# Relation messages as three passes of rounded weight halves, and residual rows gathered straight into the result tile

## The edit

- The E jobs of MSG become split jobs too: VectorE makes hT_b for them, and their product is three fp32r passes with `w_a` and `w_b`. ScalarE rounds `w_sb` into `w_a` in four parts in steps 2 and 3, GpSimd subtracts for `w_b`. The weights load earlier, the destination list later.
- The copy of a finished message from PSUM moves from VectorE to ScalarE, two jobs later.
- All the one-hot lanes of SORT are made by GpSimd (a quarter was VectorE's), and the types of the tiles are counted across partitions and turned by TensorE.
- The residual rows of AGG are gathered into `orow`, where the result is then formed: two blocks per MSG step from the sixth on, eight in BRIDGE, the others in AGG; messages are gathered seven steps ahead instead of four.

```diff
-ASLOTS, ATILES = 4, 4
+ASLOTS, ATILES = 7, 4
...
+AHEAD0, AHEAD = 5, 2
...
-                halves = pair in SPLIT[st.kind] if is_dense else st.kind == AGG
+                halves = pair in SPLIT[st.kind] if is_dense else True
...
-        def lanes_on_dve(c):
-            return c % 4 == 3
-
         def last_edge(st):
             return max(j.e for j in st.jobs if not j.dense) + 1
 
         def edge_x(st, q):
-            return gs[:, st.gx + 2 * q:st.gx + 2 * q + 2, :]
-
-        def stores_in(slots):
-
-            return [(u, 16 * sum(1 for i in range(MSTEPS) if i % MSLOTS == u)) for u in slots]
+            if st.kind == MSG:
+                return gs[:, st.gx + 2 * q:st.gx + 2 * q + 2, :]
+            b = st.nth * ATILES + 2 * q
+            return orow[:, b:b + 2, :]
...
-            load_list(rowd_i, dst, P + 1, s_ldst)
-            for s in range(5, XRING):
-                load_x(s)
             for k in range(KC):
                 sp.dma_start(w_sb[:, k * R * F:(k + 1) * R * F].rearrange("p (r o) -> p r o", r=R),
                              W[:, k * P:(k + 1) * P, :].rearrange("r p o -> p r o")).then_inc(s_w, 16)
+            for s in range(5, XRING):
+                load_x(s)
+            load_list(rowd_i, dst, P + 1, s_ldst)
...
+            for c in range(WPARTS):
+                pool.wait_ge(s_rounded, c + 1)
+                part = slice(c * WPART, (c + 1) * WPART)
+                G.tensor_tensor(w_b[:, part], w_sb[:, part], w_a[:, part].bitcast(F32), ALU.subtract).then_inc(s_halved, 1)
+
             pool.wait_ge(s_cols, 1)
             for b in range(BLOCKS):
-                if not lanes_on_dve(b // BATCH):
-                    wait(pool, s_perm, b + 1 - RING)
-                    G.tensor_scalar(lanes[:, b % RING, :], iota_f[:, :], coll[:, b:b + 1], None,
-                                    ALU.is_equal).then_inc(s_lane, 1)
+                wait(pool, s_perm, b + 1 - RING)
+                G.tensor_scalar(lanes[:, b % RING, :], iota_f[:, :], coll[:, b:b + 1], None,
+                                ALU.is_equal).then_inc(s_lane, 1)
 
             def gather_x(st):
-                into = g_in if st.kind == MSG else a_in
-                first = 0 if st.kind == MSG else TILES
-                for k in range(st.edge_tiles):
-                    c = first + st.nth * st.edge_tiles + k
+                for k in range(MTILES):
+                    c = st.nth * MTILES + k
                     G.indirect_dma_start(
                         out=gs[:, st.gx + k, :], out_offset=None, in_=x[:, :],
-                        in_offset=bass.IndirectOffsetOnAxis(ap=gidx[:, c:c + 1], axis=0)).then_inc(into[st.slot], 16)
+                        in_offset=bass.IndirectOffsetOnAxis(ap=gidx[:, c:c + 1], axis=0)).then_inc(g_in[st.slot], 16)
+
+            def gather_block(b):
+
+                G.indirect_dma_start(
+                    out=orow[:, b, :], out_offset=None, in_=x[:, :],
+                    in_offset=bass.IndirectOffsetOnAxis(ap=gidx[:, TILES + b:TILES + b + 1], axis=0)
+                ).then_inc(a_in[b // ATILES], 16)
 
             def gather_m(st):
                 for k in range(ATILES):
@@ -423,26 +445,35 @@
                 st = pl.step(s)
                 wait(pool, m_out[st.slot], 16 * st.turn)
                 gather_x(st)
-
-
-            pool.wait_ge(s_turned, 3)
-            for t, under in enumerate(((3,), (4,), (), (0,))):
-                for u, count in stores_in(under):
-                    pool.wait_ge(m_out[u], count)
-                pool.sem_inc(fetches, 1)
-                gather_x(pl.step(AGG0 + t))
-            for u, count in stores_in((1, 2)):
-                pool.wait_ge(m_out[u], count)
+                if st.nth == AHEAD0 - 1:
+                    pool.wait_ge(s_turned, 3)
+                    pool.wait_ge(s_halved, WPARTS)
+                    pool.sem_inc(fetches, 1)
+                if st.nth >= AHEAD0:
+                    for b in range(AHEAD * (st.nth - AHEAD0), min(AHEAD * (st.nth + 1 - AHEAD0), free_after_sort)):
+                        gather_block(b)
+            fetched = min(AHEAD * (MSTEPS - AHEAD0), free_after_sort)
+            pool.wait_ge(fin_e, last_edge(pl.step(BRIDGE0 - 1)))
+            pool.wait_ge(s_need, 1)
+            pool.wait_ge(s_weights, 1)
+            pool.sem_inc(fetches, 1)
+            for b in range(fetched, min(fetched + 2 * ATILES, BLOCKS)):
+                gather_block(b)
+            fetched = min(fetched + 2 * ATILES, BLOCKS)
+            for u in range(MSLOTS):
+                pool.wait_ge(m_out[u], 16 * sum(1 for i in range(MSTEPS) if i % MSLOTS == u))
             pool.sem_inc(fetches, 1)
             for t in range(ASLOTS):
                 gather_m(pl.step(AGG0 + t))
-            for s in range(AGG0, ROOT0 - ASLOTS):
-                pool.wait_ge(fin_e, last_edge(pl.step(s)))
-                pool.sem_inc(fetches, 1)
-                gather_x(pl.step(s + ASLOTS))
-                gather_m(pl.step(s + ASLOTS))
-
-            pool.wait_ge(s_need, 1)
...
+            def take_message(j):
+                if j and not j.dense and not j.agg:
+                    act.wait_ge(prods, j.n + 1)
+                    A.activation(edge_x(j.step, j.pair), psO[j.n % PSLOTS][:, :, :], ACT.Copy).then_inc(fin_e, 1)
+
+            def round_weights(c):
+                if c == 0:
+                    act.wait_ge(s_w, 16 * KC)
+                A.activation(w_a[:, c * WPART:(c + 1) * WPART], w_sb[:, c * WPART:(c + 1) * WPART],
+                             ACT.Copy).then_inc(s_rounded, 1)
...
+                    take_message(pl.job(j.n - 2))
                     if pl.job(j.n + 2):
                         norm(pl.job(j.n + 2))
+                    if 2 <= st.s < 4:
+                        round_weights(2 * (st.s - 2) + i)
...
-                        landed = g_in[st.slot] if st.kind == MSG else a_in[st.slot]
-                        dve.wait_ge(landed, 16 * st.edge_tiles * (st.turn + 1))
+                        if st.kind == MSG:
+                            dve.wait_ge(g_in[st.slot], 16 * MTILES * (st.turn + 1))
+                        else:
+                            dve.wait_ge(a_in[st.nth], 16 * ATILES)
...
-                    if lanes_on_dve(c):
...
-                qb = iota_f[0:1, 0:TILES].rearrange("a (r q) -> a r q", r=1).broadcast_to([1, R - 1, TILES])
-                eb = total[0:1, 3, 0:R - 1].rearrange("a (r q) -> a r q", q=1).broadcast_to([1, R - 1, TILES])
-                link(V.tensor_tensor(begun[:, :, :], qb, eb, ALU.is_ge))
-                link(V.tensor_reduce(tile_type[:, :], begun[:, :, :].rearrange("a r q -> a q r"), AX_X, ALU.add))
+                dve.wait_ge(s_line, 1)
+                link(V.tensor_copy(line_f[:, :], line_i[:, :]))
+                link(V.tensor_scalar(begun[:, :], total[:, 3, 0:R - 1], line_f[:, 0:1], None, ALU.is_le))
+                to_pe(V.tensor_reduce(tile_col[:, :], begun[:, :], AX_X, ALU.add))
 
             def pack_types():
+                from_pe()
+                link(V.tensor_copy(tile_type[:, :], psP[0:1, 0:TILES]))
...
-                elif st.kind == MSG:
-                    dve.wait_ge(prods, j.n + 1)
-                    V.tensor_copy(edge_x(st, j.pair), psO[v][:, :, :]).then_inc(fin_e, 1)
                 else:
                     if j.tile + 2 < BLOCKS:
                         dve.wait_ge(carry, j.tile + 3)
                     else:
                         dve.wait_ge(joins, BLOCKS)
-                    n = min(2, pl.FULL - j.tile)
-                    V.scalar_tensor_tensor(out=orow[:, j.tile:j.tile + n, :], in0=psO[v][:, 0:n, :], scalar=0.0,
-                                           in1=edge_x(st, j.pair)[:, 0:n, :], op0=ALU.max, op1=ALU.add).then_inc(fin_e, 1)
...
-                        if j.dense or st.kind == MSG:
+                        if j.dense:
...
-                    for t in range(2):
-                        r = types_now[2 * j.pair + t]
-                        for k in range(KC):
-                            ins = MM(psO[v][:, t, :], hT[u][:, t * KC + k, :], w_sb[:, bass.ds(r * F + k * R * F, F)],
-                                     start=(k == 0), stop=(k == KC - 1))
+                    for i, (left, right) in enumerate(((hT_a, w_a), (hT_a, w_b), (hT_b, w_a))):
+                        if i == 2:
+                            pe.wait_ge(hb_ready, j.k + 1)
+                        for t in range(2):
+                            r = types_now[2 * j.pair + t]
+                            for k in range(KC):
+                                ins = MM(psO[v][:, t, :], left[u][:, t * KC + k, :], right[:, bass.ds(r * F + k * R * F, F)],
+                                         start=(i == 0 and t == 0 and k == 0), stop=(i == 2 and t == 1 and k == KC - 1),
+                                         skip_group_check=True)
```

More of the change, by code:

```diff
@@ L34 @@
 PRE_STEPS, LINK_STEPS, BRIDGE_STEPS = 4, 6, 4
-GTILES = 34
-AGG_X = (18, 22, 26, 0)
-AGG_M = (4, 8, 12, 30)
```

(62 more changed lines are left out.)

## The program it belongs to

```python
h = jnp.maximum(_layernorm(x, axis=-1), 0.0)
# _L0_gnn_ref(h, W, W_root, bias, edge_index, edge_type), R = 8, FIN = FOUT = 256
src, dst = (edge_index[0], edge_index[1])
seg = dst * r + edge_type
sums = jax.ops.segment_sum(x[src], seg, num_segments=n * r)
cnt = jax.ops.segment_sum(jnp.ones_like(src, dtype=x.dtype), seg, num_segments=n * r)
mean = (sums / jnp.maximum(cnt, 1.0)[:, None]).reshape(n, r, fin)
out = jnp.einsum('nri,rio->no', mean, W) + x @ W_root + bias
return jax.nn.relu(out)
# and the result: x = x + that
```

## The kernel as it stood

| | us |
|---|---|
| median of 3 runs (lowest to highest) | 762.99 (761.23 to 763.77) |
| the profiled execution's own time | 762.09 |
| its span in the profile | 760.3 |

### Profiler output for the unedited kernel

The page is one execution under the profiler, slowest core; times in us unless marked ns, Lnnn a source line. Parts: engine busy times, 40 slices in busy tenths (PEclk is TensorE's granted clock), DMA queues, the critical chain, the costliest instruction groups (busy, mean ns, idle before and its releaser), DMA issues.

```text
span 760.3 us, 16022 instructions
## 1 busy us (share of the span) xinstructions
PE 712.4 (94%) x5177; PEld 667.2 (88%) x5177; DVE 646.7 (85%) x1393; ACT 518.2 (68%) x1100; POOL 445.4 (59%) x503
## 2 busy tenths in 40 slices
PE   4899998999899899999999999999999999999990
PEld 3699998899888788998999999999999999999990
DVE  6999989778878888769888888888888889999980
ACT  4555556777667567767677777777777788888860
POOL 1097437455545544435477777777777777766321
PEclk9999999999999999999999999999999999999995
DMA  6844458767767668869566777767777779999741
GB/s 225 295 158 150 166 208 306 260 219 229 250 196 231 214 211 199 275 219 323 204 241 232 225 231 243 231 226 240 242 238 217 245 245 347 332 332 331 264 163 50
DMA packets 68327, 178.88 MB, mean 235 GB/s; under 512 B 10429, under 2 KB 26968, under 8 KB 68246
## 3 DMA queue, kind: packets, MB, share of 16 engines
q1 hardware_dynamic: 48294, 125.26, 47.2%
q0 software_dynamic: 19536, 51.79, 22.5%
q10 hardware_dynamic: 416, 0.79, 0.3%
HBM read 100.82 MB, written 78.56 MB: 236 GB/s over the span
## 4 chain that ended last, share of the span: by engine, by line
PE 81%; DVE 12%; issue 2%; DMA 1%; ACT 1%; POOL 0%; SPq 0%; POOLq 0%; ACTq 0%; DVEq 0%
PE psO L961 42%; PE psT L925 14%; PE psO L946 10%; PE psO L950 6%; PE psO L974 6%; DVE raw L550 4%; PE psR L914 3%; DVE xr L787 2%; DVE hT_b L779 1%; DMA xr<-in_x_dram 1%; ACT hT_a L488 1%; DVE back L701 1%; DMA out_dram<-xr 0%; DVE gs L791 0%; DVE rank L592 0%
## 5 line engine op out<-in xcount | busy, mean ns | idle before, releaser
L410 POOL DMA_INDIRECT gs<-in_x_dram,gidx x208 | 204.5, 983 | 152.3 <-issue 69.6
L480 ACT ACTIVATE h<-xr,nmean,rstd 128x256 f32<-128x256 f32 x392 | 212.4, 590 | 49.6 <-DVE nmean L560 49.6
L925 PE MATMUL psT<-ident,h 128*128 128x128 f32 x1200 | 181.6, 274 | 10.9 <-ACT h L480 10.4
L961 PE MATMUL psO<-wr_a,hT_a 128*128 128x256 f32 x912 | 187.7, 328 | 0.0
L779 DVE TENSOR_TENSOR hT_b<-psT,hT_a 128x512 fp32r<-128x512 f32 x228 | 155.8, 683 | 28.8 <-ACT hT_a L488 28.7
L925 PEld LDWEIGHTS psT<-ident,h 128*128 128x128 f32 x1200 | 145.1, 142 | 27.9 <-issue 10.3
L787 DVE SCALAR_TENSOR_TENSOR xr<-psO,xr 128x512 f32<-128x512 f32 x196 | 134.1, 684 | 27.0 <-PE psO L961 26.8
L961 PE MATMUL psO<-wr_a,hT_b 128*128 128x256 f32 x912 | 147.0, 283 | 4.9 <-DVE hT_b L779 4.8
L961 PEld LDWEIGHTS psO<-wr_a,hT_a 128*128 128x128 f32 x912 | 140.8, 190 | 8.3
L961 PE MATMUL psO<-wr_b,hT_a 128*128 128x256 f32 x912 | 145.8, 282 | 0.0
L488 ACT ACTIVATE hT_a<-psT 128x512 fp32r<-128x512 f32 x228 | 132.9, 583 | 17.1 <-PE psT L925 14.0
(11 more groups left out here) (161 smaller groups left out, 603.4 us busy)
## 6 DMA issues: line engine op xcount, KB each, us to landing
out_dram<-xr SPq DMA_DIRECT2D x98, 512.0 KB, 3.3
xr<-in_x_dram SPq DMA_DIRECT2D x97, 512.0 KB, 5.8
msgs<-gs SPq DMA_DIRECT2D x18, 768.0 KB, 4.4
smat<-dsts SPq DMA_DIRECT2D x25, 256.0 KB, 4.8
gs<-in_x_dram,gidx POOLq DMA_INDIRECT x208, 3.9
w_sb<-in_L_gnn_W_dram SPq DMA_DIRECT2D x2, 1024.0 KB, 12.0
gs<-msgs,midx POOLq DMA_INDIRECT x100
out_dram<-orow,oidx POOLq DMA_INDIRECT x99
```

The source lines that it names most:

```text
L410: G.indirect_dma_start(out=gs[:, st.gx + k, :], out_offset=None, in_=x[:, :], in_offset=bass.IndirectOffsetOnAxis(ap=gidx[:, c:c + 1], axi ...
L480: ins = A.activation(h[j.n % 2][:, c, :], rows1, ACT.Relu, scale=rstd[u][:, t:t + 1], bias=nmean[u][:, t:t + 1])
L925: ins = nc.tensor.transpose(psT[j.n % 2][:, t * KC + k, :], h[j.n % 2][:, t, k * P:(k + 1) * P], ident[:, :])
L961: ins = MM(psO[v][:, t, :], left[u][:, t * KC + k, :], right[:, k, :], start=False, stop=(not j.agg and i == len(terms) - 1 and t == 1 and ...
```

## A guess before measuring

The prediction took TensorE to bound the kernel in MSG and AGG. From 763 us it took 12 for MSG and 1 for LINK, with 0 for row fetching and AGG, giving 750 us, between 742 and 766.

## Measured

New time over old: 1.0138, so slower.

The changed kernel takes 772.82 us (median of 4 runs, 770.63 to 774.47); the kernel before, beside it, 762.11 us. The ratio is 1.0138 with a 95% interval of 1.0103 to 1.0172: slower by about 10.7 us, where 750 us had been forecast.

A forecast was written before the change was run, and what follows sets the result against it.

The forecast's parts named there:

- The 12 us that MSG was to give in return: MSG: net gain of about 12 us, from 17 us saved on edge jobs with 5 us put on stalls.
- The step that failed: MSG edge jobs: three fp32r passes take 1.42 us instead of 1.73, saving 0.31 us for each of 54, 17 us.
- priced it by VectorE's sum of work per step: MSG, eight steps with a task over 2 us: VectorE's work makes about 11 to 11.7 us, TensorE would need 9.9.
- The rival of the forecast: MSG edge jobs: run-time weight addresses cost 0.05 us more per matmul, 32 us for 648; time 780 us; chance of slower 0.12.
- The 5 us that the forecast set aside for stalls: MSG: 5 us lost because TensorE needs VectorE's subtraction before each third pass, sometimes right behind a long task.
- The gathers were said to have room: Fetching of rows: it has room, so the change there was counted as 0 us.
- The lanes of SORT on GpSimd alone: SORT: 25 more lanes at about 0.59 us bring GpSimd from 39.1 to 54 us, which fits; relieving VectorE gives nothing.
- the 174 expected: ScalarE in MSG: 54 more copies of about 0.58 us, 31 us on top of 142.4; full but not over.

## Afterwards

### Why the forecast failed

The change was forecast to bring 762 to 750 us and it took 772.8 us, 10.7 us more than before. **The kernel became slower mainly because GpSimd's subtraction for the weights' lower half held up VectorE on the critical path before SORT: 9.2 of the 12.4 us between the two spans had come in by the end of SORT, and without the subtraction the kernel took 5.2 us less. The 12 us that MSG was to give in return did not come (MSG took 2.7 us more), because a chain through VectorE's tasks and ScalarE, and no longer TensorE's matmuls alone, sets most of its steps once the edge products are shorter.** Point by point; "the repaired kernel" is the changed one with zero in place of the weights' lower half, so without the subtraction, and with GpSimd's wait for the destination columns two steps later:

- *The step that failed: 0.31 us for each of 54 edge jobs, 17 us, all on the path.* The saving of one product is real: three fp32r passes take 1.43 us where the fp32 product took 1.73. But TensorE's busy time in MSG fell by 6.0 us only (196.1 to 190.1), and its idle time grew by more. In the repaired kernel, which took 764.2 us, MSG still took 203.5 us against 203.7 before.
- *Why it lay off the path.* In eight of the 18 steps a task of VectorE of 2 us or more stands in a chain that leads from the end of a dense product through VectorE's add, statistics, the task (2.3 us for a scan), the last statistics, ScalarE's standard deviation (0.3) and hT_a (0.6) to the next product. TensorE's edge jobs of that time run in the chain's shadow, whatever they cost. The forecast saw the task, but priced it by VectorE's sum of work per step. It is latency: VectorE waited 32.7 us in MSG of the repaired kernel, and with fp32 edges and VectorE busy in 131.1 of 209.1 us, such steps still took about 12 us. With the long parts of the tasks cut out (14.3 us of VectorE's work), the kernel before gained 6.5 us, the repaired one 13.3 us, and only then the three passes were ahead, 750.9 against 754.9 us.
- *The other steps gained little too.* From first edge product to first edge product, the eight long steps took 11.2 to 13.0 us before and 11.5 to 13.7 us in the repaired kernel, and steps with a short task 10.7 to 11.0 us before and 10.4 to 11.1 us repaired: in MSG's first steps the chain that ended last now leads from step to step through ScalarE and mostly VectorE, where before it ran through TensorE alone. Just the last two whole steps, which have no task, fell from 10.7 to 9.7 us.
- *The middle edge job.* In 13 of the 18 steps the middle one of the three edge products takes 0.45 to 0.58 us longer than the others, 6.5 us together. ScalarE's new message copy makes its hT_a land about half a microsecond later, TensorE's wait for hT_a stands ahead of its arithmetic for the run-time weight addresses, and the first weight load comes 0.33 us after hT_a instead of 0.6 us or more. With fp32 edges and ScalarE's copies kept, eight middle products were slow as well, by 0.22 to 0.32 us; before the change one was, by 0.1. This was read from the traces; no run moved the copy or the address arithmetic. The rival of the forecast, run-time addresses that cost more than the matmuls, had the right place, but a far smaller size than 0.05 us for each of 648 matmuls.
- *The 5 us that the forecast set aside for stalls* were too few by a little: TensorE waited 14.0 us for hT_b in MSG of the changed kernel and 7.0 us less for hT_a than before, so 7.0 us more in all. Making hT_b before the task, in the repaired kernel, took away the 11.0 us of waiting for hT_b there, put 15.8 us of waiting for hT_a where 2.9 had been, and left the time at 764.1 us.
- *The price of the preparation was counted as zero.* The forecast left out the subtraction on GpSimd. Its four pieces take 2.35 us each; beside the first two a cast and a shift on VectorE grew from 0.23 to 2.13 and 2.36 us, beside the last two ten one-hot operations grew from 2.94 to 5.02 us (the first of them alone took 2.35), and TensorE, left idle, was granted 1.2 GHz for stretches of 3.4 us. SORT began 7.1 us late and ended 9.2 us late. With the subtraction left out and zero in its place, SORT ended at 103.9 us instead of 112.1 and the kernel took 767.6 us, 5.2 us less. The Trainium skill, "SBUF — State Buffer", section "Who interferes with whom", says that GpSimd and VectorE share one pair of ports, held for a whole instruction, and that casts and tensor_scalar operations of VectorE can use it when their operands meet its conditions; by that rule a small cast that starts behind a 2.35 us subtraction waits for its end, and the trace agrees (the first subtraction runs from 29.17 to 31.53 us, the cast from 29.49 to 31.61).
- *The gathers were said to have room.* They had, in bandwidth, but GpSimd's program is in order. In the changed kernel it stood 23.0 us waiting for the destination columns before it could fetch the rows of the sixth MSG step, and VectorE waited up to 4.1 us for them. With that wait two steps later the time fell by 3.4 us, from 767.6 to 764.2 us.
- *What held.* The lanes of SORT on GpSimd alone cost nothing: without the subtraction SORT lasts 64.7 us, as before. ScalarE's 54 message copies brought it to 164.6 us in MSG, below the 174 expected, and this load was not the limit: with the tasks cut, MSG fell by 13.8 us with the same load on it. What cost was the place of the copies.

The sum: 5.2 us for the subtraction, 3.4 us for the wait before the gathers, and 2.8 us by which the repaired kernel is still above the kernel before (764.18 against 761.36). These are steps from one measured time to the next, so that they add up proves nothing; each is known to a microsecond or two. The last 2.8 us were not taken apart by a run. The traces show two things in them: TensorE waits 3.1 us for the first gathered message of AGG, where it waited 0.9 before (eight blocks of `x` are now gathered ahead of the messages), and it was granted 1.2 GHz in three stretches of 3.4 us, the kernel before in none until its end. With the edge jobs alone back in fp32 (and so neither rounding nor subtraction), the kernel took 764.2 us: the three passes with all that they need cost 8.6 us here, and the rest of the change 2.8.

### What to carry to other kernels

Before a matmul saving is multiplied by its count, follow one step of the chain of waits: a job that runs beside a long operation in another engine's in-order program saves nothing, and a second chain just under the first one takes over as soon as the first gets shorter. An operation moved to an engine with free time still delays what stands behind it there: look at who waits for the next one. A preparation that runs "on an idle engine" has a price if that engine is GpSimd and VectorE is on the path: look at which small VectorE operations fall into the same microseconds. A wait put into an in-order queue delays all that stands behind it, so put it behind the last work that doesn't need it.

### What the runs showed of the hardware

- A GpSimd tensor_tensor of 128 x 1024 fp32 elements (2.35 us) stretched a VectorE cast of 128 columns from 0.23 to 2.13 us; a GpSimd memset of the same tile at the start, where VectorE had little to do, took 3.61 us in all for its four parts and left SORT's begin at most 1.0 us late.
- It goes the other way too: a gather that GpSimd issued during VectorE's 2.28 us scan took 2.83 us, its neighbours 0.95:

```profile
198.76 0.95 POOL L425 DMA_INDIRECT gs<-in_x_dram,gidx  x1 [0.30 <-issue]
200.01 2.83 POOL L425 DMA_INDIRECT gs<-in_x_dram,gidx  x1 [0.30 <-issue]
203.14 0.95 POOL L425 DMA_INDIRECT gs<-in_x_dram,gidx  x1 [0.30 <-issue]
```

- A matmul whose weight address comes from a register costs no more than others as long as its arithmetic can run ahead (1.42 us for twelve); right behind a wait it delayed the first weight load, to 0.33 us after the data had landed, and the product took about 0.5 us more.
- An idle gap can cost twice, but not each one does. In the changed kernel TensorE was granted 1.2 GHz for 3.4 us at a time from 29.7, 36.5, 46.8, 265.2 and 374.4 us. Just before four of these stretches it had waited 2.6, 2.4, 1.7 and 2.4 us, before the first 1.1 and 0.8 us. But after waits of 2.5, 1.9 and 2.1 us (which began at 185, 237 and 288 us) it kept 2.4 GHz, and so did the kernel before after waits of 1.1 and 1.2 us near 30 us and of up to 1.8 us in MSG. What decides between them no run here shows.
